# Gated cross-attention and a routed expert layer on one core: GpSimd's lower halves ordered after VectorE's sum of choices, an index compare without a cast, and loaded counts with asserted bounds

### Which function is being tuned?

```python
x = x + tanh(g_xattn[0]) * xattn(layernorm(x), ctx, ctx, encoding, Wq, bq, Wk, bk, Wv, bv, Wm, bm)
x = x + tanh(g_ffn[0]) * ffn(layernorm(x))

def routed_moe(x, gate_w, w0, w1, wo):            # ffn, on 2048 rows
    logits = einsum('td,de->te', x, gate_w)
    top_logits, top_idx = top_k(logits, 2)
    top_w = softmax(top_logits)
    cw = zeros((T, 8)).at[arange(T)[:, None], top_idx].add(top_w)
    for e in range(8):
        h = silu(x @ w0[e]) * (x @ w1[e])
        out = out + cw[:, e:e + 1] * (h @ wo[e])
```

### What was edited?

`choose` compares the integer indices themselves with the row 0 to 7, and the copy of the indices to float is gone. `gap`, a small subtraction that ScalarE waits for, now runs ahead of `choose` in the odd phases. GpSimd waits, before `rows_lower` of a batch, for that batch's `SEL`. Three of the loads in `Steps` lose the argument that leaves out the run-time check of their bounds; the bounds stay.

```diff
-        self.L, self.IX, self.IF = sb("L", [128, 2, 8]), sb("IX", [128, 2, 8], U32), sb("IF", [128, 2, 2])
+        self.L, self.IX = sb("L", [128, 2, 8]), sb("IX", [128, 2, 8], U32)
...
     def choose(b):
         step.settle()
-        step(dve.tensor_copy(m.IF[:, :, :], m.IX[:, :, 0:2]))
         oh = m.OH[:, 2 * b:2 * b + 2, :, :]
         step(dve.tensor_tensor(oh, m.io8[:, :].rearrange("p (a c e) -> p a c e", a=1, c=1).to_broadcast([128, 2, 2, 8]),
-                               m.IF[:, :, :].rearrange("p i (k o) -> p i k o", o=1).to_broadcast([128, 2, 2, 8]), ALU.is_equal))
+                               m.IX[:, :, 0:2].rearrange("p i (k o) -> p i k o", o=1).to_broadcast([128, 2, 2, 8]), ALU.is_equal))
...
             if s == 9:
+                gap(b)
                 choose(b)
-                gap(b)
...
         if ph % 2 and 0 <= (ph - 3) // 2 < NB - 1:
+            pool.wait_ge(S["chosen"], (ph - 3) // 2 + 1)
             rows_lower(pool, m, S, (ph - 3) // 2)
...
-        self.n = nc.values_load(at(e), min_val=LEAST - 3, max_val=14, **kw)
-        self.last = nc.values_load(at(25 + e), min_val=LEAST - 2, max_val=MAXT - 2, **kw)
-        self.first = nc.values_load(at(8 + e), min_val=LEAST - 1, max_val=MAXT - 1, **kw) if e else None
+        self.n = nc.values_load(at(e), engines=[engine], min_val=LEAST - 3, max_val=14)
+        self.last = nc.values_load(at(25 + e), engines=[engine], min_val=LEAST - 2, max_val=MAXT - 2)
+        self.first = nc.values_load(at(8 + e), engines=[engine], min_val=LEAST - 1, max_val=MAXT - 1) if e else None
```

### What did one profiled run look like?

The page is one execution under the profiler, slowest core; times in us unless marked ns, Lnnn a source line. Parts: engine busy times, 40 slices in busy tenths (PEclk is TensorE's granted clock), DMA queues, the critical chain, the costliest instruction groups (busy, mean ns, idle before and its releaser), DMA issues. The chain is left out here.

```text
span 1089.8 us, 18879 instructions
## 1 busy us (share of the span) xinstructions
PE 1041.8 (96%) x5894; PEld 424.8 (39%) x5894; DVE 803.5 (74%) x1643; ACT 672.4 (62%) x921; POOL 385.1 (35%) x491
## 2 busy tenths in 40 slices
PE   7999999999999999898988999999999999999997
PEld 3323333333333233232343444444444444444443
DVE  7888999889798898999696757667367575655632
ACT  2288787868677787787745646657266474644321
POOL 3685568767575864330161101111110111011101
PEclk9999999999899999999999999999999999999999
DMA  6456464333252222233266868858467675764333
GB/s 205 123 142 215 130 222 126 117 98 121 69 175 82 92 98 99 69 128 117 98 179 186 226 145 179 201 135 221 81 146 211 146 185 108 221 149 78 65 54 49
DMA packets 182223, 149.65 MB, mean 137 GB/s; under 512 B 122672, under 2 KB 144176, under 8 KB 182128
## 3 DMA queue, kind: packets, MB, share of 16 engines
q1 hardware_dynamic: 170432, 126.06, 41.2%
q0 software_dynamic: 7456, 17.57, 8.1%
q10 hardware_dynamic: 4240, 4.84, 1.6%
HBM read 73.80 MB, written 40.28 MB: 105 GB/s over the span
## 5 line engine op out<-in xcount | busy, mean ns | idle before, releaser
L1544 PE MATMUL psum<-W,xs 128*128 128x512 f16 x1824 | 398.5, 380 | 4.6 <-DMA xs<-xs 2.4
L625 ACT ACTIVATE W<-psum,es 128x512 f32<-128x512 f32 x512 | 320.1, 688 | 59.8 <-PE psum L386 57.6
L877 DVE TENSOR_REDUCE MX<-psum 128x2 f32<-128x1024 f32 x256 | 308.2, 1218 | 32.8 <-PE psum L375 31.1
L1544 PEld LDWEIGHTS psum<-W,xs 128*128 128x128 f16 x1824 | 177.4, 98 | 224.2 <-issue 8.9
L386 PE MATMUL psum<-stg 50*128 50x512 f16 x512 | 164.1, 387 | 11.5 <-DVE ON L903 2.8
L1818 POOL DMA_INDIRECT out<-xs,target x34 | 53.1, 1562 | 278.5 <-ACT xs L724 278.2
L375 PE MATMUL psum<-stg 48*128 48x512 f16 x512 | 143.4, 385 | 7.7 <-DVE MX L877 7.6
L1674 DVE TENSOR_TENSOR xs<-xs,psum 128x512 f32<-128x512 f32 x68 | 45.9, 685 | 127.9 <-ACT xs L709 127.9
L399 PE MATMUL psum<-W 128*32 128x512 f32 x1024 | 137.7, 610 | 0.0
L709 ACT ACTIVATE xs<-psum,i 128x512 f32<-128x512 f32 x68 | 46.1, 681 | 131.9 <-PE psum L1544 105.8
L750 DVE SCALAR_TENSOR_TENSOR W<-stg,scw,W 128x1024 f16<-128x1024 f32 x96 | 117.3, 1279 | 8.9 <-ACT W L736 8.9
(11 more groups left out here) (244 smaller groups left out, 1178.0 us busy)
## 6 DMA issues: line engine op xcount, KB each, us to landing
stg<-in_w SPq DMA_DIRECT2D x16, 2048.0 KB, 8.5
stg<-in_wo SPq DMA_DIRECT2D x7, 2048.0 KB, 10.1
stg<-scr SPq DMA_DIRECT2D x186, 64.0 KB, 2.3
Xs<-zero SPq DMA_DIRECT2D x33, 264.0 KB, 3.4
scr<-W SPq DMA_DIRECT2D x32, 256.0 KB, 2.4
W<-W SPq DMA_DIRECT2D x60, 128.0 KB, 2.0
xs<-in_x SPq DMA_DIRECT2D x8, 512.0 KB, 4.1
out<-xs SPq DMA_DIRECT2D x8, 512.0 KB, 3.6
```

The costliest lines, as they stand in the source:

```text
L625: act.activation(m.Pb[:, c % 2, hh, :], m.home(tile), ACT.Exp, scale=m.es[:, hb // 2:hb // 2 + 1]).then_inc(S["exped"], 1)
L877: dve.tensor_reduce(m.MX[:, hb % 2, c0:c0 + 9:8], m.psS[tile % 2], AX_X, ALU.max, negate=True).then_inc(S["maxed"], 1)
L1544: return pe.matmul(out, rows, m.wh[(e % 2, w)][:, wp, cols], start=start, stop=stop)
```

### What were the times without the change?

| what | value |
| --- | --- |
| time, median of 3 runs | 1093.61 us (1091.94 to 1095.59) |
| span of the profiled execution | 1089.8 us |
| TensorE busy | 1041.8 us (96%) |
| VectorE busy | 803.5 us (74%) |
| ScalarE busy | 672.4 us (62%) |
| GpSimd busy | 385.1 us (35%) |
| TensorE, VectorE busy in 190 to 340 us (attention) | 143.94, 131.60 us of 150 |
| TensorE, VectorE busy in 592 to 1077 us (experts) | 484.94, 290.11 us of 485 |

### What happened to the run time?

Run time went down by 0.78%.

The changed kernel takes 1083.99 us (median of 9 runs, 1082.49 to 1085.15); the kernel before, in 9 runs now, 1091.94 us (1086.11 to 1095.59). The ratio is 0.9922, with a 95% interval of 0.9903 to 0.9941, so the kernel is about 8 us faster: 8.0 by the medians, 8.5 by the ratio. The profiled execution of the changed kernel took 1082.82 us, with a span of 1081.0 us against the 1089.8 us of before.

A forecast was written before the change was run, and what follows sets the result against it. The prediction took TensorE as nearly full in attention, waiting for VectorE. From 1093.6 us, -4.0 us for idle time removed and +0.5 us for checks made -3.5 us: 1090.1 us, range 1086.5 to 1094.5 us.

The forecast's parts named there:

- The main cause: In attention, GpSimd's lower halves hold up VectorE's sum of choices; ending this collision was to save about 4 us.
- Where the collision costs time: In attention, VectorE's delayed reductions (line 877) free banks late, so TensorE idles before the scores, 4.95 us in three batches.
- About 4 us, since some of it is likely to return as the next wait: Of TensorE's 4.95 us idle in three attention batches, about 4 us was expected to go, the rest likely to return.
- The checks: Run-time checks of loaded counts, chiefly at the experts' start: each shorter than a load, mostly hidden, charged 0.5 us.
- The cast, "mostly hidden": Dropping the cast was to save VectorE a few tenths of a microsecond per batch, mostly hidden.
- The rival: TensorE's 23 checks each cost a load, none hidden: 7.0 us, time 1095.6 us; slower by over 0.3% had chance 0.11.

### Why was the prediction wrong?

It forecast 1090.1 us, in a range from 1086.5 to 1094.5, and the kernel took 1083.99. The main cause was named rightly and sized at about half. In the kernel before, GpSimd's lower halves (2.17 us) start just ahead of VectorE's sum of choices, or of the compare before it, in three batches; VectorE's instruction then lasts about 2 us instead of 0.2, and ends with GpSimd's. With GpSimd made to wait for the sum, this collision is gone. Only that wait was needed: with the wait and the checks, and the cast and the old order kept, the kernel took 1083.92 us; with the checks alone it took 1092.54 us, like the kernel before.

- Where the collision costs time: right. The forecast said that VectorE's delay reaches TensorE through the reductions that free the banks of scores, with 1.75, 1.85 and 1.35 us of idle TensorE. What the scores waited for these reductions fell from 7.6 to 2.4 us over the span. A delay of VectorE by 2.02 us in the same three batches, with no collision, brought 6.5 us back.
- "About 4 us, since some of it is likely to return as the next wait": this is the step that failed, in size; the whole change gained about 8 us. Little of the idle time returned as a wait in these batches: TensorE was busy 4.2 us more in 74 us around the three places. And the sum had no term for TensorE's clock. In the trace of before, TensorE came out of each of the three idle times at half its clock, 0.50 of full speed in 222 to 225, 284 to 290 and 349 to 351 us, 6.8 us lost beside the 4.95 us of idle time. These rows stand in the trace of the kernel before, so the price could have been in the sum. The stretch from the first to the fifth batch's sum took 251.7 us there, 247.1 to 247.6 us in the three other traces with such a delay, and 239.8 and 240.7 us in the two without: the delay cost 6.5 to 11.9 us in this stretch. With the checks alone against the wait and the checks, it is 6.8 us: 4.6 us of idle time, and 2.2 us in which TensorE was busy longer with the same matmuls, with 1.7 us lost to the clock.
- How much of the gain is the clock's, on the median, stays open. The trace of before had three falls in three idle times; with the checks alone, another trace with three such idle times had one. Over the whole span the traces show no gain of clock (0.990 before, 0.989 after, since the changed kernel's clock fell at other places), while TensorE's busy time fell by 2.0 us and its idle time by 6.8. The granted clocks of the timed runs average 0.9901 in 26 runs of the kernel before and 0.9916 in 9 of the changed one, which over 1085 us is an estimate of 1.6 us. So most of the 8 us is idle time that went, and the clock's part is likely to be smaller than the 6.8 us of the one trace.
- The range was too narrow below because it had no term for the clock, and because its base came from three runs: their median was 1093.61 us, that of nine is 1091.94, and 1.7 us of the miss is this base. 26 runs of the kernel before spread from 1084.37 to 1100.23 us, 9 of the changed kernel from 1082.49 to 1085.15. The fastest of the 26 had a mean granted clock of 0.998 and the slowest 0.984, so the clock goes with part of the spread; no run isolated it.
- The checks: 0.5 us was charged, and the judgement that they are shorter than a load and mostly hidden was right. One took 0.17 us in TensorE's queue and 0.21 us in VectorE's. Alone they changed the time by 0.3 us, within an interval from -2.2 to 4.3 us. VectorE's first work behind its loads at the start of the experts came after an idle time of 1.07 us in the kernel before, and of 1.68 us in all five traces with checks: 0.6 us. The 72 matmuls behind TensorE's restart there took 1.5 us longer in the changed kernel, because the clock was at 0.50 in their first 3 us; before, it was full in them. Whether the later start brings on this fall isn't shown, since only one trace has no checks.
- The cast, "mostly hidden": right with GpSimd's wait in place, where the kernel with the cast and without it took the same. Without that wait, the compare and the order with the checks took 1088.52 us, 3.7 us under the kernel before, while the collisions stayed. That is unexplained in part.
- The rival, that TensorE's checks cost as much as loads and none is hidden, did not come about.

### What carries over to other kernels?

Where TensorE is nearly full, an idle time can cost more than its length: read the granted clock of the microseconds behind it before summing, and read it over the whole span after the change, since a fall can move instead of going. Where a small two-operand VectorE instruction lasts ten times as long as usual and ends with a GpSimd instruction, order the two with a semaphore, if GpSimd has time to spare; here, with the wait and the checks alone, 0.59 us of waiting on GpSimd saved VectorE 1.8 to 2.0 us in each of three batches and the kernel 8 us. When some idle times cost the clock and others of the same length don't, one trace of a kernel is a poor measure of their price; compare several, and the granted clocks of the timed runs.

### What did the runs show of the hardware?

The fall of TensorE's clock did not follow from the length of the idle time alone. Twelve idle times of 0.89 to 2.16 us at the same place, in four traces (the kernel before, the checks alone, the compare and the order without GpSimd's wait, and VectorE made late with no collision), were followed by a fall seven times (in one of them it began 0.1 us before the end of the idle time): three of three, one of three, two of three and one of three. In the two traces with GpSimd's wait and no added delay, where TensorE's longest idle time from 200 to 360 us was 0.55 us, the clock stayed full in that stretch.

A fall also cost different amounts: in the kernel before, 3.4 us after the idle time of 1.85 us and 1.7 us after those of 1.75 and 1.35 us, with TensorE busy without a break at the lower clock. Where TensorE also waited for others, a fall seems to have cost less time than clock: from the fifth batch to the experts, the changed kernel lost 3.6 us more clock than the kernel before and took 1.3 us longer, of which the checks account for 0.6 us.
